# Six inputs in a row, tables on ScalarE's queue, 24 idle matmuls: the first steps of a four-layer spectral kernel

### What is the reference?

```python
# x: (64, 64, 64, 32) float32; four layers, each x + conv(groupnorm(x)), 16 groups over (h, w, two channels)
x = x + L0(_gn(x), w1r .. w4i)   # rfftn over d, h, w padded to 127, 4 corner blocks of 16x16x16 modes mixed over channels, irfftn
x = x + L1(_gn(x), grid, W)      # spline bases per channel
x = x + L2(_gn(x), W, b)         # 3x3 convolution of signs, W.sum(axis 0)
x = x + L3(_gn(x), W)            # rfft2, 32x32 modes mixed over channels, irfft2

def _gn(v, G=16, eps=1e-5):
    g = v.reshape(B_, H_, W_, G, C_ // G)
    m = jnp.mean(g, axis=(1, 2, 4), keepdims=True)
    s = jnp.var(g, axis=(1, 2, 4), keepdims=True)
    return ((g - m) / jnp.sqrt(s + eps)).reshape(v.shape)
```

### What was edited?

The six first inputs are issued one behind the other, ahead of every table. `fh` and `fw` are issued by ScalarE on its own queue, before its first work, and each has a semaphore: TensorE waits for `fh` ahead of its first transform, and for `fw` ahead of its first one over the columns. `avg`, `mine` and `ident` come behind the sixth input. The idle matmuls are 24 in place of 39.

```diff
-        s_const, s_warm, s_stat_in = pl.sem("const"), pl.sem("warm"), pl.sem("stat_in")
+        s_fh, s_fw, s_warm, s_stat_in = pl.sem("fh_in"), pl.sem("fw_in"), pl.sem("warm"), pl.sem("stat_in")
...
-            load(0)
-            sp.dma_start(fh[:], consts["fh0"]).then_inc(s_const, 16)
-            load(1)
-            sp.dma_start(fw[:], consts["fw0"]).then_inc(s_const, 16)
-            load(2)
+            for s in range(BUFS):
+                load(s)
             for dst, name in ((st.avg, "avg0"), (st.mine, "mine0"), (ident, "ident")):
                 sp.dma_start(dst[:], consts[name]).then_inc(s_stat_in, 16)
-            for s in range(3, BUFS):
-                load(s)
             for dst, name in ((l0.fd, "fd0"), (l0.ed, "ed0"), (l0.diag, "diag8"), (l0.box, "box0")):
                 sp.dma_start(dst[:], consts[name]).then_inc(l0.tables_in, 16)
...
+            act.dma_start(fh[:], consts["fh0"]).then_inc(s_fh, 16)
+            act.dma_start(fw[:], consts["fw0"]).then_inc(s_fw, 16)
             order_last(0)
...
                 pe.wait_ge(s_rows, len(BANKS) * (n + 1))
+                if n == 0:
+                    pe.wait_ge(s_fw, 16)
...
             pe.wait_ge(s_warm, 1)
-            keep_warm(39)
-            pe.wait_ge(s_const, 32)
+            keep_warm(24)
+            pe.wait_ge(s_fh, 16)
```

### What does the profiler show before the change?

How to read it: one execution, slowest core, us unless ns; L and a number is a source line. 1 busy time by engine, 2 the same in 40 slices (tenths; PEclk the granted TensorE clock), 3 DMA queues, 4 the chain that set the end, 5 groups by cost and what they waited for, 6 DMA issues and landing times. The chain is left out here.

```text
span 842.0 us, 20603 instructions; the slowest of 8 cores (828.9 to 842.0 us)
## 1 busy us (share of the span) xinstructions
PE 641.2 (76%) x8743; PEld 424.4 (50%) x8743; DVE 532.3 (63%) x1078; ACT 281.5 (33%) x467; POOL 286.3 (34%) x318
## 2 busy tenths in 40 slices
PE   8999998897547667656667566557899988989567
PEld 5877777775324444324344333245345443457566
DVE  3888887698425575456655485527989797734214
ACT  2655555431101111011111011013768585823111
POOL 5998895699996000000000000006312224100000
PEclk9999999999776777788877778879999999999788
DMA  8999999289999999999999999546674435434453
GB/s 256 329 337 334 332 327 334 97 264 333 292 313 347 337 345 339 345 339 324 344 344 341 338 342 336 191 128 193 155 180 101 126 87 140 146 114 102 102 152 152
DMA packets 46998, 211.27 MB, mean 251 GB/s; under 512 B 16488, under 2 KB 27080, under 8 KB 33468
## 3 DMA queue, kind: packets, MB, share of 16 engines
q1 hardware_dynamic: 39462, 199.83, 73.6%
q0 software_dynamic: 2528, 6.25, 2.7%
q10 hardware_dynamic: 4918, 3.89, 1.5%
HBM read 183.22 MB, written 9.44 MB: 229 GB/s over the span
## 5 line engine op out<-in xcount | busy, mean ns | idle before, releaser
L759 DVE TENSOR_TENSOR B_cross<-B_pm,L_diag 128x1024 f32<-128x1024 f32 x63 | 77.2, 1225 | 128.6 <-PE B_pm L827 127.2
L827 PE MATMUL B_pm<-L_w,B_sz 128*32 128x256 f32 x960 | 85.7, 517 | 67.3 <-DMA L_w<-in_L_conv_w 67.2
L827 PE MATMUL B_pm<-L_w,L_shared 128*32 128x256 f32 x1024 | 86.9, 500 | 57.3 <-DMA L_w<-in_L_conv_w 54.4
L651 POOL DMA_DIRECT2D K_im<-B_y x2 | 1.4, 683 | 280.8 <-ACT B_y L726 280.8
L827 PEld LDWEIGHTS B_pm<-L_w,B_sz 128*32 128x32 f32 x960 | 37.8, 139 | 105.7 <-issue 54.2
L827 PEld LDWEIGHTS B_pm<-L_w,L_shared 128*32 128x32 f32 x1024 | 40.6, 138 | 96.2 <-issue 45.5
L764 DVE TENSOR_REDUCE B_r<-B_cross 128x128 f32<-128x1024 f32 x63 | 76.9, 1220 | 2.2
L414 POOL COPY L_once<-L_w 128x768 f32<-128x768 f32 (+2 forms) x60 | 71.4, 1237 | 8.0 <-DMA L_w<-in_x 7.7
L528 PE MATMUL A_ph<-A_fh,L_once 128*64 128x68 f32 x1664 | 64.8, 225 | 8.7 <-issue 6.0
L528 PEld LDWEIGHTS A_ph<-A_fh,L_once 128*64 128x64 f32 x1664 | 59.0, 137 | 17.8 <-issue 7.2
L1428 ACT ACTIVATE C_square<-C_wk,K_shut 128x2048 f32<-128x2048 f32 x32 | 63.2, 1996 | 7.3 <-DVE C_wk L1577 7.3
(11 more groups left out here) (209 smaller groups left out, 1133.3 us busy)
## 6 DMA issues: line engine op xcount, KB each, us to landing
L_w<-in_L_conv_w SPq DMA_DIRECT2D x56, 2048.0 KB, 27.8
L_w<-in_x SPq DMA_DIRECT2D x20, 1024.0 KB, 18.9
L_once<-in_x SPq DMA_DIRECT2D x12, 1024.0 KB, 19.1
L_w<-in_L_conv_w SPq DMA_DIRECT2D x20, 512.0 KB, 19.2
C_copies<-C_xt SPq DMA_DIRECT2D x40, 128.0 KB, 4.1
L_once<-in_L_conv_w SPq DMA_DIRECT2D x8, 512.0 KB, 10.0
C_four<-in_x_own SPq DMA_DIRECT2D x4, 1024.0 KB, 9.4
C_copies<-in_L_conv_W SPq DMA_DIRECT2D x2, 2048.0 KB, 10.6
```

Source lines behind the costliest of these rows:

```text
L759: dve.tensor_tensor(cross[:], P_m[half][:, :].rearrange("p (n b) -> p n b", b=8), l0.diag[:].unsqueeze(1).broadcast_to([128, 128, 8]), ALU ...
L827: ins = pe.matmul(P_m[half][kg * 32:kg * 32 + 32, at:at + 256], SZ[kw % 2][:, 2 * half + k2, hh * 4 + kg, 2 * s:2 * s + 2] .rearrange("p r ...
```

### How long did it take before?

| what | value |
|---|---|
| runs | 841.59, 842.18, 845.2 us; median 842.18 |
| profiled execution, span of the slowest core (core 7) | 842.0 us |
| spans of all cores | 828.9 to 842.0 us |
| PE, DVE, ACT, POOL busy over the span | 76%, 63%, 33%, 34% |
| DMA, whole span | 211.27 MB, mean 251 GB/s |
| queue of SyncE (q1) | 199.83 MB |
| stage forward, by the timeline | steps until about 141 us, turning after that |

### Faster or slower?

New time over old: 1.0030, so close to no change.

| | before | after |
|---|---|---|
| median | 841.42 us (837.43 to 872.43, 20 runs) | 844.59 us (841.4 to 873.63, 20 runs) |
| ratio, with its 95% interval | | 1.0030 (1.0018 to 1.0042) |
| profiled execution, time and slowest core's span | span 842.0 us (core 7) | 841.83 us, span 840.0 us (core 5) |

The highest values of both kernels are executions in which the cores of one die show a lower clock and a longer time; the ratio leaves them out. The change costs 0.3%, about 2.5 us. The profiled execution of after is one of its quickest, so its span does not show the loss; what follows reads stretches in it, not its end.

What follows compares the result with a forecast made beforehand. The prediction took transfers to bound the first stage; its one counted term, fuller early transfers, ends that stage about 0.8 us earlier and the rest follows, giving 841.4 us, with 838.4 to 844.0 us for 8 in 10.

Steps and rivals of the forecast that it cites:

- What bounds the first stage: First stage: transfers bind it, DMA engines busy 0.99 at 334 GB/s between 30 and 60 us; it ends with the last input.
- The start of the first transform: TensorE's first transform, at the kernel's start: moves from 13.84 to about 9.3 us, but those 4.5 us are off the path.
- The gain of 0.8 us from better filling: Early transfers, 221 against 334 GB/s in the first 13.8 us: fuller transfers end the first stage about 0.8 us earlier.
- The rest follows: Everything behind the first stage: moves earlier with it by about 0.8 us, since transfers stop after it and restart with it.
- The way to the other side: First inputs: tables compete in the same DMA engines, delaying the first input and successors about 2 us, giving 844.2 us.

### Why the prediction missed

**The main cause.** The change made the kernel 0.3% slower (844.59 against 841.42 us, ratio 1.0030, 1.0018 to 1.0042) because it takes 15 idle matmuls and their weight loads, 30 instructions, out of TensorE's program. The program is fetched in blocks of 16 KB, 256 instructions, and the borders between blocks fall 14 or 15 matmuls later in the work wherever the traces show them. In bursts of small matmuls TensorE runs into such a border before the block is there. With the new borders one burst of 256 matmuls near 760 us has two exposed stalls (0.96 and 1.13 us on the slowest core) where it had one (0.75 us), and a wait for a transfer near 811 us grows from 3.6 to 4.2 us in the mean of all traces. The last stage is 2.75 us longer in all; how much of that each stall carries is open.

Four results say that it is the place of the borders. With 24 in place of 39 idle matmuls and nothing else changed, the kernel before took 1.0050 and, on another chip, 1.0028 of its time. With 39 idle matmuls so shortened that they lasted like 24, which leaves TensorE idle but keeps the length of its program, it took 0.9987. With 15 tiny matmuls put behind the 24 of the changed kernel, the ratio was 0.9996. With 152 idle matmuls in the kernel before (24 + 128, most of them tiny), which is one whole block more than 24 and places the borders alike, it was 1.0030 again.

**What bounds the first stage.** The prediction said: its transfers, so the stage ends when the last input is through. The traces agree: the transfers ran at 339 GB/s after, 334 before, at a share of 1.00 and 0.99 between 30 and 60 us, and the stage's steps ended at 138.6 us in the mean of the cores against 139.5. One reading was off: it called GpSimd (27.21 of 30 us) the next in line, but TensorE with 28.87 was the busier of the two.

**The start of the first transform.** It was put at 9.3 us, a third of GpSimd's first 3.54 us behind the start of its copies at 8.07. It came at 9.5 to 11.2. The first input landed later, and TensorE followed the first copy by 1.65 us and not 1.2. That it was not on the path, as said, fits the runs: the time was the kernel before's whether the first transform started at 12.5 us in the mean of the cores (with the 39 shortened idle matmuls, ratio 0.9987) or at 10.2 (in the changed kernel with 15 tiny ones more, 0.9996).

**The gain of 0.8 us from better filling.** The prediction let the first stage end 0.8 us earlier, since the transfers would fill better at the start. The traces have 0.9 us, with a standard error of 0.9: allowed, not proved. The 841.4 us that it gave is this gain taken from 842.2, the median of three runs. Twenty runs put the kernel before at 841.42, so the same sum would have given 840.6, and the measured time lies 4.0 us above that and not 3.2.

**"The rest follows".** This step failed. Behind the first stage the prediction took all durations as fixed and moved them by 0.8 us; in the mean of the traces the last stage became 2.75 us longer in place of that. It counted the idle matmuls as time, 10.66 x 24/39 us, and not as instructions. The profile of the kernel before had the sign of it. Its waits put 14.2 us of TensorE's idle time in the last stage to "issue":

```profile
PE C_pa L1843 <- issue: 9.1, 4, 5.0
PE C_pb L1843 <- issue: 3.9, 2, 3.1
PE C_pf L1843 <- issue: 1.2, 1, 1.2
```

The longest, 5.0 us, stands at the start of a burst and need not be a border. But in the timeline of the same core such gaps stand around runs of exactly 128 small matmuls:

```profile
797.45 2.29 PE L1843 MATMUL C_pa<-C_copies,C_four 128*32 128x32 f32 x128 [1.61 <-issue]
800.93 2.34 PE L1843 MATMUL C_pa<-C_copies,C_four 128*32 128x32 f32 x128 [1.19 <-issue]
804.52 0.60 PE L1843 MATMUL C_pa<-C_copies,C_four 128*32 128x32 f32 x24 [1.24 <-issue]
```

Read beside the 69 fetches of 16 KB on the page, they say that a program of another length shifts them. Whether the sum grows or shrinks could have been guessed only by going through the bursts.

**The way to the other side.** The prediction's rival was 844.2 us, by tables that compete with the first input and delay it by about 2 us. The time is close to the measured one by luck, and the reason is wrong. The first input did come 1.3 us later (8.5 against 7.2 us, mean of the cores), but with the tables moved alone the ratio was 0.9999 (0.9978 to 1.0020): so no cost of the delay can be seen at the end. Six buffers between the queue and the readers are the likely reason, which no run tested.

**The range** of 838.4 to 844.0 us ended 0.6 us short. It had given 0.79 to a change within 0.5% either way, and the change was within it; but a gain was forecast, and the measured interval (1.0018 to 1.0042) lies wholly on the slow side.

### What carries over to other kernels?

Count what an edit does to the number of instructions on an engine that issues bursts of short ones, even if it takes out only idle work at the start: the borders between blocks of 256 instructions shift everywhere behind it. Gaps of "issue" spaced by 128 matmuls with their weight loads are such borders here, and their shift alone made the 0.3% of this change; a control with the same number of instructions (with tiny or shortened ones) separates it from the edit's own effect. Where one part of a change turns out to carry all of its effect, ask next which of that part's properties does: the time it took, the activity it kept up, or the space it filled in the program.

### What did the runs show of the hardware?

- In a burst of matmuls with 32 columns, a block of 128 takes about 2.4 us to execute and the next start after a border comes 3.55 us after the last one (760.73 to 764.28 us in the changed kernel): there TensorE executes faster than its program arrives. The 113 stalls inside the burst near 760 us, over all traces, end 1.2 to 1.6 us after a 16 KB packet of the program has arrived.
- A float32 matmul stands in TensorE's program as two: 15 of them, with 256 columns each, showed as x30.
- The granted clock fell to 0.78 to 0.91 over the first 20 us on all eight cores with the shortened idle matmuls, and the time did not move (0.9987). The transfers bound that stage: between 30 and 60 us they ran at a share of 0.99 to 1.00 before and after the change. In the changed kernel only one core showed such a fall (0.83).
